# Moving the value sums between the two halves of a pair of cross-attention steps

## The edit

Before, a period ran on PE as: units 0 and 1, the four scores of the even step, unit 2, two scores of the odd step, unit 3, the other two, the sums of the period before, then small jobs. After, it runs: units 0 and 1, the four scores of the even step, the sums, units 2 and 3, the four scores of the odd step (in the order 0, 2, 1, 3, which alternates the places in PE's rows), then small jobs. Nothing else differs: neither the instructions nor their operands, nor the order on the other engines.

```diff
                         for j in (0, 2, 1, 3):
                             mm = score(2 * k, j)
                         mm.then_inc(s_scores, 1)
-                    for n in units[2:3]:
+                    if 1 <= k <= KEND:
+                        sums(2 * k - 2)
+                        sums(2 * k - 1)
+                    for n in units[2:4]:
                         maximum_unit(n)
                     if 0 <= k < KEND:
                         score_start(2 * k + 1)
-                        score(2 * k + 1, 2)
-                        score(2 * k + 1, 3)
-                    for n in units[3:4]:
-                        maximum_unit(n)
-                    if 0 <= k < KEND:
-                        score(2 * k + 1, 0)
-                        score(2 * k + 1, 1).then_inc(s_scores, 1)
-                    if 1 <= k <= KEND:
-                        sums(2 * k - 2)
-                        sums(2 * k - 1)
+                        for j in (0, 2, 1, 3):
+                            mm = score(2 * k + 1, j)
+                        mm.then_inc(s_scores, 1)
                     for kind, i in aux_of(k):
                         small_job(kind, i)
```

## The computation

```python
x = x + xattn(layernorm(x), ctx, ctx, Wq, bq, Wk, bk, Wv, bv, Wo, bo)   # 4096 keys
x = x + attn(layernorm(x), ...)      # softmax and random features, local mask
x = x + ffn(layernorm(x), ...)       # attention with 4 key heads, then 8 experts

def xattn(q, k, v, ...):
    qh, kh, vh = heads(q @ Wq + bq), heads(k @ Wk + bk), heads(v @ Wv + bv)
    scores = einsum('bhqd,bhkd->bhqk', qh, kh) * 0.25
    return concat(einsum('bhqk,bhkd->bhqd', softmax(scores), vh)) @ Wo + bo
```

## Baseline

| quantity | value |
|---|---|
| time, median of 3 runs | 871.59 us (869.47 to 871.7) |
| profiled execution | 868.75 us, span of its profile 867.0 us |
| PE busy, share of the span | 751.4 us, 87% |
| DVE busy | 533.6 us, 62% |
| ACT busy | 479.1 us, 55% |
| granted clock of PE, share of full speed, mean | 0.943 |

### One profiled run, no edit

The page is one execution under the profiler, slowest core; times in us unless marked ns, Lnnn a source line. Parts: engine busy times, 40 slices in busy tenths (PEclk is TensorE's granted clock), DMA queues, the critical chain, the costliest instruction groups (busy, mean ns, idle before and its releaser), DMA issues. The chain is left out here.

```text
span 867.0 us, 15251 instructions
## 1 busy us (share of the span) xinstructions
PE 751.4 (87%) x6126; PEld 458.6 (53%) x6126; DVE 533.6 (62%) x1059; ACT 479.1 (55%) x629; POOL 88.9 (10%) x154
## 2 busy tenths in 40 slices
PE   5787999999999999999999882899966687899996
PEld 3353555555555555565555552556635454466765
DVE  5479778777787777878850187766646685301114
ACT  2322677777777777777789664655543473311111
POOL 0100331013200132000024012000001000000000
PEclk9878799999999999999999996899997699799999
DMA  7868053425544255443500001400000600000000
GB/s 270 111 91 139 13 73 52 56 43 74 74 56 56 37 74 74 61 62 43 112 2 2 1 1 44 164 1 2 2 1 1 194 1 14 1 1 0 1 0 25
DMA packets 23072, 43.93 MB, mean 51 GB/s; under 512 B 8345, under 2 KB 16666, under 8 KB 19926
## 3 DMA queue, kind: packets, MB, share of 16 engines
q1 hardware_dynamic: 22312, 42.56, 27.4%
q10 hardware_dynamic: 690, 0.40, 0.2%
HBM read 17.00 MB, written 0.52 MB: 20 GB/s over the span
## 5 line engine op out<-in xcount | busy, mean ns | idle before, releaser
L660 DVE TENSOR_REDUCE mx<-ps 128x1 f32<-128x512 f32 x448 | 278.1, 684 | 78.6 <-PE ps L719 78.6
L619 ACT ACTIVATE PT<-ps 128x1024 f32<-128x1024 f32 x256 | 259.2, 1025 | 43.6 <-PE ps L737 37.0
L719 PE MATMUL ps<-stack,QSx 48*128 48x512 f32 x512 | 180.4, 502 | 28.4 <-DVE mx L660 16.1
L737 PE MATMUL ps<-QTx,stack 50*128 50x256 f32 x1024 | 156.4, 303 | 2.4 <-ACT PT L619 2.4
L753 PE MATMUL ps<-PT,Vg 128*32 128x256 f32 x2048 | 137.1, 385 | 0.2 <-ACT PT L619 0.2
L719 PEld LDWEIGHTS ps<-stack,QSx 48*128 48x128 f32 x512 | 69.8, 189 | 116.3 <-DVE mx L660 66.5
L737 PEld LDWEIGHTS ps<-QTx,stack 50*128 50x128 f32 x1024 | 114.9, 187 | 16.6 <-ACT PT L619 8.2
L753 PEld LDWEIGHTS ps<-PT,Vg 128*32 128x32 f32 x2048 | 53.4, 109 | 39.9 <-ACT PT L619 0.9
L1786 DVE SCALAR_TENSOR_TENSOR PT<-ps,Qg,PT 128x256 f32<-128x256 f32 x32 | 14.0, 479 | 86.6 <-PE ps L1866 86.6
L1814 ACT ACTIVATE kpt<-ps 128x512 f32<-128x512 f32 x32 | 19.1, 597 | 79.6 <-PE ps L1843 79.6
L1843 PE MATMUL ps<-lnT,ctxT 128*128 128x512 f32 x128 | 59.2, 618 | 0.0
(11 more groups left out here) (250 smaller groups left out, 856.2 us busy)
## 6 DMA issues: line engine op xcount, KB each, us to landing
stack<-kpt SPq DMA_DIRECT2D x192, 128.0 KB, 4.6
ctxn<-in_ctx_dram SPq DMA_DIRECT2D x8, 512.0 KB, 10.0
ctxT<-in_L_ffn_w_dram SPq DMA_DIRECT2D x8, 512.0 KB, 7.0
big<-in_L_ffn_w_dram SPq DMA_DIRECT2D x8, 512.0 KB, 7.7
kpt<-in_L_attn_Wqkv_w_dram SPq DMA_DIRECT2D x1, 768.0 KB, 5.1
X<-in_x_dram SPq DMA_DIRECT2D x1, 512.0 KB, 4.6
out_dram<-X SPq DMA_DIRECT2D x2, 256.0 KB, 2.2
biases<-in_L_attn_Wqkv_b_dram SPq DMA_DIRECT2D x1, 384.0 KB, 5.2
```

Of the source, the lines that this page charges most:

```text
L619: act.activation(PTs[s % 4], ST[s % 2], ACT.Exp, scale=SCALE).then_inc(s_probs, 1)
L660: dve.tensor_reduce(mx[:, g % 2, u % 8, u // 8:u // 8 + 1], max_bank(n), AX.X, ALU.max).then_inc(s_max_reduced, 1)
L719: pe.matmul(max_bank(n), QSx[t, g % 2, r // 2, :], stack[t, g % 2, r // 4, 512 * c:512 * c + 512], start=True, stop=True).then_inc(s_max_s ...
L737: return pe.matmul(ST[s % 2][:, tile, 256 * jj:256 * jj + 256], stack[rows, g % 2, jj, P * t:P * t + P], QTx[rows, g % 2, 2 * jj:2 * jj + ...
```

## Measured

Change in run time: +1.4%.

The changed kernel takes 883.26 us, median of 4 runs (882.13 to 884.67), against 871.64 us before; the ratio is 1.014, 95% interval 1.0116 to 1.0164 (ratios here are formed over the runs and need not be the quotient of the two medians). It is slower by 11.6 us where 33 us less were forecast. The profiled execution took 882.13 us, with a span of 880.4 us.

What follows compares the result with a forecast made beforehand. It took DVE's 2.48 us of reductions per period as the new bound: 48 x 0.2 + 62 x 0.5 = 41 us saved, less 8 us for waits, leaves 33 us, so 838.5 us, range 820 to 856.

Steps and rivals of the forecast that it cites:

- 33 us less were forecast: Whole kernel: 41 us saved in cross-attention periods, less 8 us given back, leaving 33 us saved and 838.5 us.
- PE then needs about 2.2 us, and DVE's 2.48 us become the bound: Cross-attention period without a small job: DVE's reductions set its length instead of PE's 2.71 us, saving about 0.2 us.
- The 0.31 us in which PE waits for a bank should go, because the units are spread: Cross-attention period: PE's 0.31 us idle before unit 3, until DVE frees a bank, should disappear.
- Unit 2, unit 3 and the odd scores take 0.60 us where they took 0.83: Second half of a period: given the first half's form, neighbours in different PE rows, about 0.60 us instead of 0.83.
- Periods with a job save up to 0.5 us: Periods lengthened by a job of about a microsecond: DVE has slack; 62 such periods counted at 0.5 us each.
- 8 us are given back to the copies of the keys, because shorter periods eat their slack: First unit of a half of `stack`: waits for its 12 transfers, which have about five periods, cost 8 us.
- The rival in the prediction: Odd scores behind the sums delay exponentials, then sums; 0.1 us more in 128 periods gives 884 us; slower given 0.05.
- 12 x 0.95 and 4.6 us: Transfers of a half of `stack`: 12 at about 0.95 us each to issue, 4.6 us to land, some 15 us.

## Review

### Why the prediction was wrong

**The cause.** The kernel became 1.4% slower because in a period without a small job PE went from 2.71 to 2.94 us, which took back all that the periods with projections gained, and because the last group, which has no maximum units, took 34.53 instead of 31.24 us. The 2.94 us are a loop through the three PSUM banks, in which a period's four maximum units, each a matmul on PE and a reduction on DVE, take turns: unit 2's matmul until DVE starts (0.52), its reduction (0.68), the signal (0.07), unit 1 with the four even scores behind it (0.67), the sums (1.00). Before, the same kind of loop ran through units 0 and 3, with unit 3 and only two scores (0.43) ahead of the sums: 0.53 + 0.68 + 0.07 + 0.43 + 1.00 = 2.71. The difference, 0.23 to 0.24 us, is the two further scores.

**The step that failed: "PE then needs about 2.2 us, and DVE's 2.48 us become the bound."** It took the larger of two engines' work for the bound. Neither was: PE waited 0.31 us and DVE 0.46 in the same period. With three banks for four units, a unit's matmul needs the reduction of the unit three turns earlier, so PE and DVE take turns in one loop, and its length is what counts. Three runs show it. With the second half regrouped but the sums left at the end, unit 3 waited again, now with four scores behind it instead of two: the period was also 2.94 us, and the kernel took 898.32 us. With the whole change but unit 1 behind the four even scores, directly ahead of the sums, it was 2.70 us, and 864.58 in all. With the whole change and reductions that read half of their scores (0.42 us instead of 0.68), the period fell by what one of its four reductions had become shorter, to 2.68 us, and the time to 853.00, with DVE idle for 1.24 us of each period.

**The 0.31 us in which PE waits for a bank should go, because the units are spread.** It stayed, at 0.31 us, and moved from unit 3 to unit 1. The Trainium skill (Perfetto Trace Analysis, section Optimization Strategy) says that the same gap, repeated on the engine that should be saturated, can mean that there is not enough SBUF or PSUM for the next tile. The trace agrees: the same 0.31 us in period after period, and what ends it is a reduction that frees one of the three banks.

**Unit 2, unit 3 and the odd scores take 0.60 us where they took 0.83.** It was nearly right: after the change they went by in 0.57 us, or 0.67 up to a job. But the first half paid for it. Its units had started as a pair in two places of PE's rows; now unit 1 waits, unit 0 goes alone, and unit 1 with the scores needs 0.67 us after the wait.

**Periods with a job save up to 0.5 us.** The full 0.5 was then used for all 62 of them. Periods with a projection saved 0.25 (3.79 to 3.54 on average), since unit 1 then waits for two reductions, 1.29 us. Those with four transposes lost 0.24 (3.30 to 3.54). The forecast gave all jobs one price.

**8 us are given back to the copies of the keys, because shorter periods eat their slack.** The periods did not become shorter, and between 100 and 470 us no wait for a DMA shows. It also looks too large: PE waited for these copies once in that window, 0.6 us before the change, 1.3 us with unit 1 behind the even scores and 0.2 us with the shorter reductions, where periods were shorter. (12 x 0.95 and 4.6 us make 16 us, not some 15; nothing hangs on it.)

**The rival in the prediction** (odd scores late, the exponential waits, 884 us) named nearly the measured time, 883.26 us, but by chance: its loop binds only in the last group, 2.19 us for a period instead of 1.99, 3.3 us in all. With the sums put back to the end, that group took 31.22 us again. In the periods with units ACT did wait more, but the sums waited for ACT only at the first step of four groups, 0.34 us each, and regrouping without moving the sums made the kernel slower still.

**What is not settled.** The second to the last group make 7.2 us of the 11.6. Of the first group, the fourteen periods from its third on ran at the full clock in both profiles and took 1.2 us more (from 100.35 to 144.07 us before, from 106.33 to 151.22 after), which is what the differences of their kinds of period add up to. The other 3 us or so are open. The group's first two periods took 2.0 us longer in the profile after, with TensorE's clock granted at half until 104.8 us instead of 95.8, and there the share of the order and of the clock was not separated; its first exponential came 3.9 us later, ahead of any changed instruction.

### What to carry to other kernels

Where two engines pass tiles through a few buffers, write down the loop (produce, consume, free, produce again) and add its lengths before believing that the busier engine is the bound; idle time on both engines was its mark here. In a queue that runs in order, everything between the instruction that waits and the next producer lies on the loop, so put the waiting instruction as late as possible: one matmul moved behind four others was worth 18.7 us here. The Trainium skill (Perfetto Trace Analysis, section Optimizing Scalar/DVE Operations) advises smaller instructions on an engine that is not saturated but causes bubbles on others. The run with reductions of 0.42 instead of 0.68 us bears out that their length counts, though there work was left out; splitting them was not tried.

### What the runs showed of the hardware

The clock that TensorE was granted differed between two executions already ahead of any changed instruction (the first of them runs at about 93 us before and 97 after). These are the windows (us: busy time and instructions of PE, PEld, DVE, ACT and POOL, then the granted clock, the DMA share and GB/s), of before and then of after:

```profile
36.00:82.00 46.00, 38.12 (x173) 22.39 (x173) 37.45 (x34) 11.94 (x27) 3.29 (x8) 0.81 0.78 109
82.00:125.00 43.00, 40.18 (x295) 20.59 (x297) 32.42 (x55) 26.30 (x28) 12.69 (x18) 0.84 0.23 42
125.00:480.00 355.00, 334.48 (x3438) 196.78 (x3438) 253.17 (x438) 269.29 (x315) 54.16 (x85) 1.00 0.39 56
```

```profile
36.00:82.00 46.00, 40.77 (x167) 25.57 (x168) 35.03 (x31) 11.25 (x26) 1.41 (x6) 0.65 0.75 106
82.00:125.00 43.00, 39.94 (x244) 19.48 (x242) 31.55 (x51) 22.38 (x24) 12.66 (x18) 0.74 0.11 28
125.00:480.00 355.00, 336.81 (x3346) 200.92 (x3344) 262.40 (x446) 260.56 (x307) 55.97 (x87) 1.00 0.41 58
```

The clock went between its two levels, 1.2 and 2.4 GHz, in the first two stretches, in which PE was 83 to 93% busy. Before, it was at 1.2 from 37.7 to 54.8 us, with PE busy for 16.94 of these 17.1 us, and from 82.1 to 95.8; after, from 36.5 to 67.2 and from 80.9 to 104.8. Then it stayed at 2.4 through the rest of the cross-attention. It does not explain the verdict: over whole runs the mean granted clock was 0.929 to 0.935 in the eight runs of before that were timed beside the experiments, and 0.928 to 0.932 in the four of after. But a difference of two single profiles (13.4 us here, against 11.6 between the medians) can hold a few us of it, and so groups were compared only where the clock was full.
